# One wait moved by two tiles, a weight split moved by four blocks, and two writes moved off a boundary

## The chip, the cores and the metric

The kernel runs on one core of a Trainium2 chip. The metric is the time of one execution on the device in microseconds (us). A core has five engines with an instruction queue each: TensorE (PE), VectorE (DVE), ScalarE (ACT), GpSimd (POOL) and SyncE (SP), which here issues transfers. Each queue runs in its written order; between queues there are only semaphores, and `wait_ge` holds its whole queue until a semaphore has counted far enough.

## The reference, cut to what matters

Eight sequences of 512 tokens with 256 channels go through two sublayers, each with its own modulation rows (shift, scale and gate) worked out from a condition vector per sequence.

```
h = layernorm(x) * (1 + ca) + sa
x = x + ga * mixer(h)
h = layernorm(x) * (1 + cb) + sb
x = x + gb * experts(h)

mixer:   p = h @ in_w.T;  h, gate = p halves of 512;  r = (conv(h) + conv_b) * silu(gate)
         m = silu(layernorm(r) @ fc_w.T + fc_b) @ cproj_w.T + cproj_b;  out = (m + r) @ out_w.T
experts: logits = h @ Wr.T + br;  the 2 best of 8 experts, softmax of their two logits as weights
         o_e = relu(h @ W1[e].T + b1[e]) @ W2[e].T + b2[e];  layernorm(h + sum of weight * o_e) * gamma + beta
```

## The kernel before

**Numbers.** Every large product is taken in three float16 passes: each operand is split in a high half (ScalarE's copy to float16) and a low half (VectorE's difference), and TensorE adds high by high, high by low and low by high in float32 (`three`, lines 281 to 283).

**Mixer stage, 0 to about 409 us.** One block is one sequence of 512 tokens, in four tiles of 128 (SUB). The loop `run(engine, body)` is written once for each engine. Iteration i works on three blocks at a time: the front of block i (projection, gate, convolution, fc), the middle of block i-1 (out_proj, x1 = x + mixer) and the routing of block i-2 (second layer norm, router logits, the top two, the places in the lists). Iterations 0, 1, 2, 6 and 7 are written out, 3 to 5 are a hardware loop. The order of the work is the order written by hand in each engine's `body`. In this document "block i" also means iteration i. On TensorE it is: h in four parts (proj_h; after two of them the spread of rstd), two parts of the gate, out_proj of tiles 0 and 1, turn_h2 (transposes of the rows h2 of block i-2), out_proj of tile 2, logits, out_proj of tile 3, the other two parts of the gate, ranks, conv, fc, turn_x of the next block, moments, the rest of fc.

**The names that the change touches.**

- `out_proj(b, j, front)` writes tile j into bank 7, 0, 1, 0 (OUT_BANK). Before tile 0 and before tile 2 it waits until ScalarE has stored the first part of the gate of the same iteration, which is read from bank 1. `o_tile` on VectorE evicts the tile, and `x1_add` on GpSimd adds x.
- `xn_norm(i+1)` on ScalarE normalizes the x of the next block ahead of the gates; when it is done SP may load x of block i+2 into the same buffer (L369), and VectorE's `ln1_stats(i+2)` (L830) reads that, between h2T_lo and the eviction of tile 2. Behind it stand ln2_stats and `top2` (to L1004), on which ranks waits.
- `h2_rows` on GpSimd (L509, L512) makes the rows h2 = xn2 * scale + shift, four tiles of two operations; turn_h2 waits for the last of them.
- `r_tile`, `r_lo`, `sq_add` on VectorE make r, its low half, and the sum over channels of its squares; `moments` (L1413 and on) waits for all low halves.
- `w_split(e)` makes the high (ScalarE, L695) and low (VectorE, L1111) float16 halves of expert e's weights from the staging buffer `stage_w` in four quarters (WQ = 4) of 128x1024; `w_next(e)` waits until those of the expert before are done and issues the load of the next two matrices into the same buffer, on ScalarE's queue. Expert 0's are loaded in iteration 2 on SP's queue.
- After the loop there is a tail in which only block 7's middle and the routing of blocks 6 and 7 are left: out_proj of block 7 (L1458), its rows h2 made by VectorE (`h2_last`), turn_h2, logits, top2, ranks, slots and the indirect writes of rows into the experts' lists (`scatter`, L495).
- `add_x1(b)` on GpSimd's queue adds the block x1 to the output in memory by an accumulating transfer of 512 KB. Two indirect scatters of zero rows (`filler`) are the first that count up `acc_added`, on which the first expert tile's accumulation waits.

**Expert stage, about 434 to 860 us.** For each expert the tokens of its list are worked on in tiles of 256: SP loads the rows (`load_rows`, L400), TensorE transposes them (L1626) and takes the two products, GpSimd adds the result to the sum in memory (L581). The first load needs all rows scattered (`lists_complete`). A last stage normalizes the sums and adds them to the output.

Of the kernel before, what the change touches and what calls it, by code (L numbers as in the profile page):

```python
# [32 lines left out]
P = 128  # L33
# [9 lines left out]
def adaln_kernel(nc, x, in_wT, convT, conv_b, ln_g, ln_b, fcT, fc_b, cproj, cproj_b, outT,  # L43
# [26 lines left out]
    with ExitStack() as ctx:  # L70
# [370 lines left out]
        def _(pool):  # L441
# [90 lines left out]
            pool.tensor_scalar(b2r[:, :, :], b2r[:, :, :], WS, None, ALU.mult).then_inc(S["b2_scaled"], 1)  # L532
            run(pool, body)
# [6 lines left out]
            add_x1(NB - 1)  # L540
# [5 lines left out]
            pool.tensor_copy(idcur[:, :], fill_id).then_inc(S["meta_used"], 1)  # L546
            pool.wait_ge(S["meta_used"], 1)
            pool.wait_ge(S["acc_filled"], 16)
            for j in range(TS):
                pool.indirect_dma_start(  # L550
                    out=moe_acc, out_offset=bass.IndirectOffsetOnAxis(ap=idcur[:, j:j + 1], axis=0),
                    in_=filler[:, j, 0:D], in_offset=None, compute_op=ALU.add).then_inc(S["acc_added"], 16)
            pool.wait_ge(S["tables_ready"], 1)

            def expert(e, first, n):
                b2e = b2r[:, e:e + 1, :]
# [43 lines left out]
        def _(act):  # L600
# [89 lines left out]
            def w_split(e):  # L690

                act.wait_ge(S["w_loaded"], (e + 1) * 32)
                for q in range(WQ):
# [9 lines left out]
            def body(i, front, mid, route, pre, pre2):  # L703
# [18 lines left out]
                if pre:  # L722
                    xn_norm(i + 1)
                if front:
                    gate(i, 0)
                    gate(i, 1)
# [20 lines left out]
                if isinstance(i, int) and i == 2:  # L747
                    w_split(0)
                    w_next(1)
# [10 lines left out]
            run(act, body)  # L760
            xn2_norm(NB - 2, 0)
# [63 lines left out]
        def _(dve):  # L825
# [280 lines left out]
            def w_split(e):  # L1106

                for q in range(WQ):
# [6 lines left out]
            def body(i, front, mid, route, pre, pre2):  # L1115
# [11 lines left out]
                if front:  # L1127
                    h_lo(i, 3)
                if mid:
# [21 lines left out]
                if front:  # L1151
# [4 lines left out]
                    sq_add(i, 1)  # L1156
                    r_tile(i, 2)
                    r_tile(i, 3)
                    r_lo(i, 2)
# [14 lines left out]
                if isinstance(i, int) and i == 2:  # L1174
                    w_split(0)


# [52 lines left out]
            for j in range(2):  # L1230
# [3 lines left out]
            top2(b - 1)  # L1234
            for j in range(2, SUB):
                o_tile(b, j)
                x1_last(b, j)
            for j in range(2, SUB):
                ln2_stats(b, j)
            ln2_aggr(b)  # L1240
            chain_x1_last()
            slots(b - 1)
# [99 lines left out]
        def _(pe):  # L1342
# [106 lines left out]
            def out_proj(b, j, front):  # L1449
# [4 lines left out]
                elif front:  # L1454
                    pe.wait_ge(S["gate_done"], (b + 1) * KI + 1)
# [14 lines left out]
            def turn_h2(b):  # L1470

                rows = h2x_last if isinstance(b, int) and b == NB - 2 else h2x
                pe.wait_ge(S["row_done"], (b + 1) * SUB)
# [238 lines left out]
```

## Time and profile before

| what | us |
|---|---|
| runs shown | 886.9 to 889.25, median 888.34 of 3 |
| the profiled execution, its own time | 888.68 |
| its span, first to last instruction | 886.9 |
| TensorE busy | 725.6 (82%) |
| VectorE busy | 531.2 (60%) |
| GpSimd busy | 391.1 (44%) |
| ScalarE busy | 351.5 (40%) |

The profile is of one execution. Busy shares are averages over stages with different limits, so a stage's price is read from its own stretch. In rows of a timeline the columns are the start, the length, the engine, the line, the operation and its tiles and count; in brackets stands the idle time of that engine just before, and who ended it.

### The profile page before, as it was taken

To read this page: it belongs to the slowest core of one execution; us is meant where nothing else is said; L and a number is where in the kernel's file an instruction comes from. 1 tells how busy PE (TensorE), PEld (TensorE's weight loads), DVE (VectorE), ACT (ScalarE), POOL (GpSimd) and SP (SyncE) were. 2 spreads that over 40 slices of the span, in tenths; PEclk is the share of its full clock that TensorE was granted. 3 is DMA by queue.
4 is the path that set the end of the run, shared out by engine and by line. 5 is a ranking of instruction groups with operands and counts; after the bars stand their busy time and mean duration, and the time that the engine had idled before them with its cause. 6 is when DMAs were issued, how large, how long until landed. Compare 5 with 4: busy or idle time off the path is not lost.

```text
span 886.9 us, 18386 instructions
## 1 busy us (share of the span) xinstructions
PE 725.6 (82%) x6372; PEld 550.4 (62%) x6372; DVE 531.2 (60%) x1275; ACT 351.5 (40%) x694; POOL 391.1 (44%) x478
## 2 busy tenths in 40 slices
PE   6478989698989899651399989999999999999800
PEld 3144546364645556341298879998889998899700
DVE  5555466765748475766175855556765555755564
ACT  4224262726354434412153533335533333533344
POOL 1200123435455454717345455556555555555521
PEclk9689999999999999885599999999999999999955
DMA  7530507533444431315653453323553332333388
GB/s 258 130 52 0 102 6 221 150 125 77 122 110 94 84 102 44 103 37 207 167 136 50 129 139 48 50 45 48 144 143 52 51 52 38 48 59 48 83 244 147
DMA packets 76906, 87.41 MB, mean 99 GB/s; under 512 B 16168, under 2 KB 67640, under 8 KB 76736
## 3 DMA queue, kind: packets, MB, share of 16 engines
q1 hardware_dynamic: 48576, 45.44, 19.0%
q0 software_dynamic: 19104, 26.75, 17.9%
q10 hardware_dynamic: 9184, 14.68, 5.1%
q8 instruction: 23, 0.38, 0.2%
q14 instruction: 19, 0.16, 0.1%
HBM read 53.45 MB, written 37.59 MB: 103 GB/s over the span
## 4 chain that ended last, share of the span: by engine, by line
PE 55%; DVE 12%; issue 9%; ACT 9%; DMA 6%; POOL 5%; SPq 2%; ACTq 1%; DVEq 0%; POOLq 0%
PE bank L281 17%; PE bank L282 16%; PE bank L283 16%; POOL expert_lists L495 2%; DVE weight_pool L1111 2%; PE bank L1626 2%; ACT front_pool L609 1%; DVE r_sb L932 1%; ACT xn L665 1%; DMA front_pool<-in_x 1%; PE bank L1403 1%; DMA moe_sum<-y_w,idcur 1%; POOL x L475 1%; ACT hT L626 1%; DMA weight_pool<-in_W2T 1%
## 5 line engine op out<-in xcount | busy, mean ns | idle before, releaser
L794 ACT ACTIVATE r_sb<-bank,b1c 128x256 f32<-128x256 f32 x288 | 119.4, 473 | 235.6 <-PE bank L283 227.8
L581 POOL DMA_INDIRECT moe_sum<-y_w,idcur x72 | 118.1, 1641 | 167.4 <-DVE y_w L1300 147.9
L281 PE MATMUL bank<-xmT,weight_pool 128*128 128x256 f16 x400 | 109.9, 275 | 1.6 <-DVE xmT L1272 1.6
L282 PE MATMUL bank<-xmT,weight_pool 128*128 128x256 f16 x400 | 109.9, 275 | 0.0
L283 PE MATMUL bank<-xmT,weight_pool 128*128 128x256 f16 x400 | 109.8, 275 | 0.0
L281 PE MATMUL bank<-weight_pool,rT 128*128 128x256 f16 x400 | 109.0, 273 | 0.1
L282 PE MATMUL bank<-weight_pool,rT 128*128 128x256 f16 x400 | 109.0, 273 | 0.0
L283 PE MATMUL bank<-weight_pool,rT 128*128 128x256 f16 x400 | 109.0, 273 | 0.0
L1289 DVE TENSOR_TENSOR rT<-r_sb,rT 128x512 f16<-128x512 f32 x144 | 100.4, 697 | 5.0
L1287 DVE CAST rT<-r_sb 128x512 f16<-128x512 f32 x144 | 62.9, 437 | 60.9 <-ACT r_sb L794 58.0
L1300 DVE SCALAR_TENSOR_TENSOR y_w<-bank,wcur,b2w 128x256 f32<-128x256 f32 x72 | 31.5, 478 | 92.8 <-PE bank L283 85.2
L475 POOL TENSOR_TENSOR x<-tmp,front_pool 128x256 f32<-128x256 f32 x28 | 20.3, 726 | 131.6 <-DVE tmp L960 131.6
L495 POOL DMA_INDIRECT expert_lists<-h2x,slot_u x56 | 59.5, 1063 | 24.9 <-issue 15.2
L281 PE MATMUL bank<-xT,in_w 128*128 128x512 f16 x128 | 50.3, 393 | 17.8 <-DVE hT L925 17.4
L281 PE MATMUL bank<-front_pool,rT 128*128 128x256 f16 x176 | 48.7, 277 | 2.9 <-DVE rT L1289 2.9
L282 PE MATMUL bank<-xT,in_w 128*128 128x512 f16 x128 | 50.3, 393 | 0.0
L283 PE MATMUL bank<-xT,in_w 128*128 128x512 f16 x128 | 50.0, 391 | 0.0
L283 PE MATMUL bank<-front_pool,rT 128*128 128x256 f16 x176 | 48.8, 277 | 0.0
L282 PE MATMUL bank<-front_pool,rT 128*128 128x256 f16 x176 | 48.7, 277 | 0.0
L281 PE MATMUL bank<-xmT,front_pool 128*128 128x256 f16 x176 | 48.0, 273 | 0.0
L283 PE MATMUL bank<-xmT,front_pool 128*128 128x256 f16 x176 | 48.0, 273 | 0.0
L282 PE MATMUL bank<-xmT,front_pool 128*128 128x256 f16 x176 | 48.0, 273 | 0.0
(262 smaller groups left out, 1778.7 us busy)
## 6 DMA issues: line engine op xcount, KB each, us to landing
xm<-expert_lists SPq DMA_DIRECT2D x37, 256.0 KB
front_pool<-in_x SPq DMA_DIRECT2D x16, 512.0 KB, 3.7
weight_pool<-in_W1T ACTq DMA_DIRECT2D x7, 1024.0 KB, 5.0
weight_pool<-in_W2T ACTq DMA_DIRECT2D x7, 1024.0 KB, 8.6
out_x<-modulation_rows SPq DMA_DIRECT2D x8, 512.0 KB, 10.4
out_x<-x POOLq DMA_DIRECT2D x8, 512.0 KB, 5.9
moe_sum<-h2x SPq DMA_DIRECT2D x7, 512.0 KB, 4.7
expert_lists<-filler SPq DMA_DIRECT2D x8, 264.0 KB, 2.3
```

The source lines that it names most:

```text
L281: pe.matmul(ps, sh, mh, start=first, stop=False)
L282: pe.matmul(ps, sh, ml, start=False, stop=False)
L283: return pe.matmul(ps, sl, mh, start=False, stop=last)
L475: pool.tensor_tensor(x1[:, j, :], tmp[:, j, :], xr[:, j, :], ALU.add).then_inc(S["x1_done"], 1)
L495: pool.indirect_dma_start(out=gathered, out_offset=bass.IndirectOffsetOnAxis(ap=slot_u[:, k, j:j + 1], axis=0), in_=rows[:, j, :], in_offs ...
L581: pool.indirect_dma_start(out=moe_acc, out_offset=bass.IndirectOffsetOnAxis(ap=idcur[:, j:j + 1], axis=0), in_=y_w[:, j, :], in_offset=Non ...
L794: act.activation(hf[:, c, :], bank[c // 2][:, (c % 2) * T:(c % 2 + 1) * T], ACT.Relu, bias=b1c[:, e * KF + c:e * KF + c + 1], scale=1 / WS)\
L1111: dve.scalar_tensor_tensor(out=split_of[e % 3][:, 1, c], in0=stage_w[:, c], scalar=WS, in1=split_of[e % 3][:, 0, c], op0=ALU.mult, op1=ALU ...
L1287: dve.tensor_copy(hm[:, 0, 2 * q:2 * q + 2, :], pair).then_inc(S["hm_hi"], 1)
L1289: dve.tensor_tensor(hm[:, 1, 2 * q:2 * q + 2, :], pair, hm[:, 0, 2 * q:2 * q + 2, :], ALU.subtract).then_inc(S["hm_lo"], 1)
L1300: dve.scalar_tensor_tensor(out=y_w[:, j, :], in0=bank[4 + j][:, 0:D], scalar=wcur[:, j:j + 1], in1=b2w[:, j, :], op0=ALU.mult, op1=ALU.add ...
L1626: mm = pe.transpose(bank[6][:, o:o + P], xm[:, j, k * P:(k + 1) * P], ident[:, :])
```

## The change

Seven edits: out_proj's wait for the gate stands before tile 2 only; expert 0's split is taken out of the end of iteration 2 and put in halves (two quarters each) into iterations 6 and 7, ahead of the gates on ScalarE and behind the last low half of h on VectorE; expert 1's load is issued after the loop; the sum of squares of channel part 1 is taken after r's tiles 2 and 3; in the tail the logits and ranks of block 6 come one out_proj tile sooner, VectorE's order of evictions, top2 and slots follows that, and block 7's rows are transposed row tile by row tile as they are made; the filler scatters are issued before the loop; the addition of the last x1 is issued ahead of expert 1.

```diff
@@ GpSimd's queue @@
+            pool.tensor_copy(idcur[:, :], fill_id).then_inc(S["meta_used"], 1)
+            pool.wait_ge(S["meta_used"], 1)
+            pool.wait_ge(S["acc_filled"], 16)
+            for j in range(TS):
+                pool.indirect_dma_start(
+                    out=moe_acc, out_offset=bass.IndirectOffsetOnAxis(ap=idcur[:, j:j + 1], axis=0),
+                    in_=filler[:, j, 0:D], in_offset=None, compute_op=ALU.add).then_inc(S["acc_added"], 16)
             run(pool, body)
...
             scatter(NB - 1, h2x)
-            add_x1(NB - 1)
             pool.wait_ge(S["b2_scaled"], 1)
             pool.wait_ge(S["row_stored"], 16 * NB)
-            pool.tensor_copy(idcur[:, :], fill_id).then_inc(S["meta_used"], 1)
-            pool.wait_ge(S["meta_used"], 1)
-            pool.wait_ge(S["acc_filled"], 16)
-            for j in range(TS):
-                pool.indirect_dma_start(
-                    out=moe_acc, out_offset=bass.IndirectOffsetOnAxis(ap=idcur[:, j:j + 1], axis=0),
-                    in_=filler[:, j, 0:D], in_offset=None, compute_op=ALU.add).then_inc(S["acc_added"], 16)
...
             def expert(e, first, n):
+                if e == 1:
+                    add_x1(NB - 1)
@@ ScalarE's queue @@
-            def w_split(e):
+            def w_split(e, quarters=range(WQ)):
...
                 if pre:
                     xn_norm(i + 1)
+                if isinstance(i, int) and i >= NB - 2:
+                    w_split(0, range((i - NB + 2) * (WQ // 2), (i - NB + 3) * (WQ // 2)))
                 if front:
                     gate(i, 0)
...
                     xT_split(i + 1)
-                if isinstance(i, int) and i == 2:
-                    w_split(0)
-                    w_next(1)
...
             run(act, body)
+            w_next(1)
             xn2_norm(NB - 2, 0)
@@ VectorE's queue @@
                 if front:
                     h_lo(i, 3)
+                if isinstance(i, int) and i >= NB - 2:
+                    w_split(0, range((i - NB + 2) * (WQ // 2), (i - NB + 3) * (WQ // 2)))
                 if mid:
                     o_tile(i - 1, 0)
...
                     r_lo(i, 1)
-                    sq_add(i, 1)
                     r_tile(i, 2)
                     r_tile(i, 3)
+                    sq_add(i, 1)
                     r_lo(i, 2)
...
                         chain(i)
-                if isinstance(i, int) and i == 2:
-                    w_split(0)
@@ VectorE, tail @@
             h2T_lo(b - 1)
-            for j in range(2):
+            o_tile(b, 0)
+            x1_last(b, 0)
+            ln2_stats(b, 0)
+            top2(b - 1)
+            o_tile(b, 1)
+            x1_last(b, 1)
+            ln2_stats(b, 1)
+            slots(b - 1)
+            for j in range(2, SUB):
                 o_tile(b, j)
                 x1_last(b, j)
                 ln2_stats(b, j)
-            top2(b - 1)
-            for j in range(2, SUB):
-                o_tile(b, j)
-                x1_last(b, j)
-            for j in range(2, SUB):
-                ln2_stats(b, j)
             ln2_aggr(b)
             chain_x1_last()
-            slots(b - 1)
             h2_last(b)
@@ TensorE's queue @@
                 elif front and j == 1:
                     pe.wait_ge(S["h_lo"], (b + 2) * KI)
-                elif front:
+                elif front and j == 2:
                     pe.wait_ge(S["gate_done"], (b + 1) * KI + 1)
@@ TensorE, turn_h2 of the last block @@
+                    for j in range(SUB):
+                        pe.wait_ge(S["row_done"], b * SUB + j + 1)
+                        for k in range(KD):
+                            mm = pe.transpose(bank[6 + k][:, j * P:(j + 1) * P], rows[:, j, k * P:(k + 1) * P],
+                                              ident[:, :])
+                            if j == SUB - 1:
+                                mm.then_inc(S["h2T_ps"], 1)
+                    return
@@ TensorE, tail @@
             out_proj(NB - 1, 0, False)
+            logits(NB - 2)
             out_proj(NB - 1, 1, False)
-            logits(NB - 2)
             out_proj(NB - 1, 2, False)
+            ranks(NB - 2)
             out_proj(NB - 1, 3, False)
-            ranks(NB - 2)
             turn_h2(NB - 1)
```

## Rows read from the trace of the kernel before

**Rows 1.** Window of the expert stage: each engine's busy us (count), then granted clock.
```profile
434.00:860.00 426.00, 399.29 (x3604) 355.14 (x3604) 253.54 (x461) 167.50 (x364) 222.55 (x253) 0.97 0.39 82
```

**Rows 2.** Lines of TensorE: busy, mean ns, idle before and its releaser.
```profile
L1458 PE MATMUL bank<-bias_rows,ones 33*128 33x256 f16 x32 | 9.3, 290 | 18.5 <-ACT gate_sb L631 18.5
```

**Rows 3.** Timeline of TensorE: the gate's waits, block 4, and block 7's wait.
```profile
90.98 0.28 PE L1458 MATMUL bank<-bias_rows,ones 33*128 33x256 f16 x1 [2.21 <-ACT gate_sb L631]
...
219.64 0.28 PE L1458 MATMUL bank<-bias_rows,ones 33*128 33x256 f16 x1 [3.23 <-ACT gate_sb L631]
...
224.11 1.04 PE L1482 MATMUL bank<-ident,h2x 128*128 128x128 f32 x8
...
232.72 0.18 PE L1503 MATMUL bank<-chosen,before 128*128 128x32 f16 x1
...
242.68 0.18 PE L1413 MATMUL bank<-before,ones 128*128 128x8 f16 x1 [0.72 <-DVE rT L937]
...
340.96 0.28 PE L1458 MATMUL bank<-bias_rows,ones 33*128 33x256 f16 x1 [1.23 <-ACT gate_sb L631]
```

**Rows 4.** Timeline of ScalarE in block 4: the first two gates.
```profile
219.00 1.06 ACT L631 ACTIVATE gate_sb<-bank 128x512 f32<-128x512 f32 x2
```

**Rows 5.** Timeline of VectorE in blocks 4 and 7.
```profile
226.58 1.40 DVE L830 BATCH_NORM_STATS2 bn<-front_pool 128x6 f32<-128x256 f32 x4
...
231.94 0.19 DVE L1004 TENSOR_TENSOR chosen<-onehot 128x32 f16<-128x32 f32 x1
...
338.47 1.62 DVE L949 TENSOR_TENSOR sT<-s_f,sT 128x512 f16<-128x512 f32 x2 [0.43 <-ACT sT L657]
```

**Rows 6.** Timeline of GpSimd: blocks 1, 4 and 7, and the boundary.
```profile
94.98 0.72 POOL L475 TENSOR_TENSOR x<-tmp,front_pool 128x256 f32<-128x256 f32 x1 [62.44 <-DVE tmp L960]
...
218.85 0.72 POOL L512 TENSOR_TENSOR h2x<-h2x,rt_row 128x256 f32<-128x256 f32 x1
...
339.53 1.14 POOL L509 TENSOR_TENSOR h2x<-xn,rt_row 128x256 f32<-128x256 f32 x1 [0.59 <-ACT xn L665]
...
424.20 1.66 POOL L550 DMA_INDIRECT moe_sum<-filler,idcur  x1 [0.28 <-POOL idcur L546]
```

**Rows 7.** Timeline of SP's DMA queue: block 4, and the boundary.
```profile
219.28 0.38 SPq L369 DMA_DIRECT2D front_pool<-in_x  x1
...
427.92 0.68 SPq L400 DMA_DIRECT2D xm<-expert_lists  x1
...
435.22 0.55 SPq L400 DMA_DIRECT2D xm<-expert_lists  x1
```

**Rows 8.** DMA view: block 4's x load (us to landing); busy tenths, 435:440.
```profile
front_pool<-in_x SPq DMA_DIRECT2D x1, 512.0 KB, 4.5
...
DMA  0000000000009363689997724120001000000000
```

**Rows 9.** Timelines of ScalarE and VectorE at the end of block 2.
```profile
159.05 3.88 ACT L695 ACTIVATE weight_pool<-weight_pool 128x1024 f16<-128x1024 f32 x4
...
163.31 4.63 DVE L1111 SCALAR_TENSOR_TENSOR weight_pool<-weight_pool 128x1024 f16<-128x1024 f32 x4
```

**Rows 10.** Windows by block: blocks 3 and 4, columns as in rows 1.
```profile
161.10:207.90 46.80, 38.61 (x338) 22.59 (x337) 32.41 (x88) 21.19 (x38) 21.18 (x27) 0.93 0.45 137
207.90:249.20 41.30, 36.98 (x338) 22.35 (x337) 27.47 (x83) 19.41 (x36) 20.02 (x26) 0.96 0.40 99
```

**Rows 11.** Windows behind block 1's gate wait, and behind moments of 2 and 3.
```profile
91.00:97.00 6.00, 6.00 (x38) 4.14 (x38) 0.42 (x1) 0.40 (x1) 0.72 (x1) 0.72 0.77 150
...
158.50:164.50 6.00, 6.00 (x32) 3.03 (x32) 4.70 (x20) 4.41 (x5) 3.37 (x3) 1.00 0.47 103
203.70:209.70 6.00, 6.00 (x22) 2.44 (x23) 3.99 (x18) 0.86 (x3) 3.37 (x3) 0.72 0.48 102
```

**Rows 12.** Timeline of TensorE: block 7's transposes, and expert 0's first rows.
```profile
401.04 1.97 PE L1482 MATMUL bank<-ident,h2x 128*128 128x128 f32 x8 [9.95 <-DVE h2x L1017]
...
433.95 1.09 PE L1626 MATMUL bank<-ident,xm 128*128 128x128 f32 x4 [25.06 <-DMA xm<-expert_lists]
```

More of the change, by code:

```diff
@@ L688, in mixer_weights_hi @@
                 split_hi(fc_w[:, 0, :], gfc_f, 1.0)
-            def w_split(e):
+            def w_split(e, quarters=range(WQ)):
                 act.wait_ge(S["w_loaded"], (e + 1) * 32)
-                for q in range(WQ):
+                for q in quarters:
                     c = slice(q * (WE // WQ), (q + 1) * (WE // WQ))
@@ L1104, in mixer_weights_lo, with w_split @@
                 dve.drain().then_inc(S["w_lo"], 1)
-            def w_split(e):
-                for q in range(WQ):
+            def w_split(e, quarters=range(WQ)):
+                for q in quarters:
                     c = slice(q * (WE // WQ), (q + 1) * (WE // WQ))
@@ L1472, in turn_h2 @@
                 rows = h2x_last if isinstance(b, int) and b == NB - 2 else h2x
-                pe.wait_ge(S["row_done"], (b + 1) * SUB)
                 if isinstance(b, int) and b == NB - 1:
                     pe.wait_ge(S["h2T_lo"], b * KD)
-                else:
-                    pe.wait_ge(S["bc_done"], b + 2)
-                    if not (isinstance(b, int) and b == NB - 2):
-                        pe.wait_ge(S["t_done"], (b + 1) * SUB + 1)
+                    for j in range(SUB):
[6 more added lines that the diff above has]
+                    return
+                pe.wait_ge(S["row_done"], (b + 1) * SUB)
+                pe.wait_ge(S["bc_done"], b + 2)
+                if not (isinstance(b, int) and b == NB - 2):
+                    pe.wait_ge(S["t_done"], (b + 1) * SUB + 1)
                 for k in range(KD):
```

## The prediction

> **What bounds the kernel now.** I first read the waits of TensorE grouped by line, then the timelines of one block engine by engine, then windows by block, and last the end of the mixer. TensorE sets the time nearly everywhere: in the expert stage it is busy 399 of 426 us at a granted clock of 0.97 [rows 1], and no edit works inside that stage except one transfer. So I look for TensorE's idle time in the first 434 us. The reader should see three kinds. The first matmul of out_proj waits for the stored gate in each of blocks 1 to 7: seven waits, 18.5 us in all [rows 2], of them 2.2 us in block 1, 3.2 in block 4 (blocks 2, 5 and 6 repeat it within 0.04) and 1.2 in block 7 [rows 3]. Block 3 lasts 46.8 us where block 4 lasts 41.3 [rows 10], because four quarters of expert 0's split, 3.9 us on ScalarE and then 4.6 on VectorE [rows 9], stand ahead of its first evictions. And at the end TensorE waits 9.95 us for the last rows of h2 and 25.1 us for expert 0's first rows [rows 12].
>
> **The gate wait.** I take block 4. Without the wait out_proj's first tile starts 3.23 us earlier, at 216.4 [rows 3]. Its bank 7 is free: the block's projection could not have started before its last reader was through. Two tiles took 4.47 us (219.64 to 224.11 [rows 3]), so turn_h2 comes at 220.9. What it needs from GpSimd, the last h2 row, is there at 219.57 [rows 6]: 1.3 us of cover. The transposes take 1.0 us, and tile 2, where the wait now stands, starts at about 221.9. ScalarE stores the first gate at about 219.6, half way through two that take 1.06 us from 219.00 [rows 4]: 2.3 us of cover. So the wait is gone, not moved.
>
> What is late next is VectorE. Its statistics of the next x started at 226.58 [rows 5] and would now be reached at 223.35. The x they read is loaded only after ScalarE's normalization; the load is issued at 219.28 and lands 4.5 us later [rows 7, 8], at 223.8. That is 0.45 us late, with tile 2's eviction and the top-2 chain queued behind it. The chain ended at 232.13 [rows 5], so it ends at 229.35, and ranks wants it at 232.72 - 3.23 = 229.49 [rows 3]. It just fits, but I deduct the 0.45, as later tasks of the same queue have no more room.
>
> **sq_add behind r_tile 2 and 3.** moments waits 0.72 us for the last low half of r [rows 3]. The addition and its own wait for a square stood ahead of the r tile on VectorE. Behind it, the addition fills the gap in which ScalarE converts that tile, so VectorE loses only about half of what it had stood for. Nothing to 0.72 us per block; I take 0.3, in blocks 0 to 6.
>
> Together a full block gains 3.23 + 0.3 - 0.45 = 3.1 us (2.7 to 3.6). Block 0 gives 0.3; block 1, which has no routing, 2.2 + 0.3 = 2.5; block 2 3.2 + 0.3 - 0.4 = 3.1; block 4 and 5 together 6.2. Block 3 becomes a block like 4: 46.8 - 41.3 + 3.1 = 8.6.
>
> **Expert 0's split in blocks 6 and 7.** A quarter costs 0.97 us on ScalarE and 1.16 on VectorE [rows 9]. In block 6, by block 4's clock, ScalarE's two quarters take the gates' place at 219.00 [rows 4], behind the normalization, and end at 221.0; the gates behind them are stored at 221.6 and 222.1, early enough for tile 2. VectorE cannot start its first quarter before 220.05 and ends the second at 222.4; queued behind are the evictions of out_proj, and turn_h2 waits for the first of them, until 222.85 in place of 224.11. So block 6 keeps 1.3 us of its 3.2, with sq_add 1.6 (0.8 to 2.5). In block 7 there is no normalization, so the quarters take its place and VectorE ends its two at about the time at which turn_h2 would come; of 1.23 us [rows 3] I keep 1.1 at most. Here VectorE's quarters run beside GpSimd's last h2 rows. An addition of GpSimd took 1.14 us instead of 0.72 when VectorE's subtraction of two operands, itself stretched to 1.62 us for two, was running [rows 5, 6]. With such a clash turn_h2 waits longer for GpSimd; I take 0.5, between 0 and 1.1.
> The Trainium skill (SBUF — State Buffer, "SBUF: two separate sides") says why: the port pair that VectorE and GpSimd share is an exclusive lock, taken by a VectorE operation with two SBUF inputs against a GpSimd operation that reads SBUF. By that rule, with both quarters ahead of both GpSimd operations, block 7 would give about 0.1; without it 1.1.
>
> **The end of the mixer.** The order of VectorE's last evictions changes, but the normalization of block 7 is still behind the same four tiles: slots(6) is moved ahead of the chain by about as much as it stood behind it. I cost this at nothing (-0.5 to +0.5). The last transposes take 1.97 us after the last row [rows 12]; row by row, only two of the eight remain behind it, 0.5 us, so 1.0 to 1.5 is saved; I take 1.0.
>
> **Off the boundary.** The first rows of expert 0 are issued at 427.92 and reach TensorE at 433.95, 6.0 us; the next load, issued at 435.22, has moved its bytes by 438, some 2.8 us [rows 7, 8, 12]. The difference, 3.2 us, is traffic beside it: the addition of x1, two filler scatters and expert 2's weights. The first two go, the weights stay. 0.5 to 4.5, as the lists too may be complete sooner; I take 2.5. The filler's two scatters in the prologue, and the wait ahead of them, fall into GpSimd's 62 idle us before its first x1 addition at 94.98; one took 1.66 us [rows 6]. Cost nothing, and about 3.5 us if that stretch were full. The x1 addition at expert 1 is one issue and one transfer; TensorE's stage has no wait on it. If the next tile's accumulation is held behind it, once, that is some 4.5 us, as for x's load of 512 KB [rows 8]; I take nothing. Expert 1's load on ScalarE's queue after block 7 costs two issues (0.4 to 0.7 us each on SP [rows 7]) ahead of a normalization that GpSimd, still at its scatters, is not yet ready for.
>
> Sum: 0.3 + 2.5 + 3.1 + 8.6 + 6.2 + 1.6 + 0.5 + 1.0 + 2.5 = 26.3 us.
>
> **The clock.** Behind the gate waits of blocks 1 and 2 the granted clock falls to its lower level, 1.2 GHz: 6 us at 0.72 [rows 11] cost 6 x 0.28 = 1.7 us each (block 2 as block 1). Without the idle time ahead I expect both gone. After moments, with its 0.7 us wait and its short matmuls, the same stretch stands in blocks 1 and 3 to 7 (0.72), but not in block 2 (1.00) [rows 11]. Which blocks have it after the change I can't derive; I leave the six and give block 2 one too: 3.4 - 1.7 = 1.7 us gained. Bounds: two more such stretches would be 3.4 lost, all gone 10 more gained.
>
> That makes 28.0 us. The profiled execution took 888.7 us (span 886.9, 1.8 around it), 0.3 above the median of the runs: 888.3 - 28.0 = 860.3, say 860.
>
> **Rivals.** (1) VectorE or GpSimd takes the place of the gate. The two covers of 0.1 and 1.3 us are thin: if x lands, or the h2 rows are stored, 1.5 us later than I work out, each of blocks 2 to 6 loses that, 7.5 us, and block 7 and the boundary give nothing (3 us): 871. The thin cover speaks for it, against it that x's load and GpSimd's rows start from events ahead of the removed wait, which keep their time within the block.
> (2) The clock gives back more: the stretches after moments vanish as they did in block 2, four to six of 1.7 us: 850 to 853. For it, sq_add and the gate wait take idle time out; against it, most of moments' short matmuls stay.
> (3) Nothing moves: the later waits take all back. Then block 4 would still be 41.3 us, 888. Only the split's move could hide like this; five blocks with 3 us of bare waiting speak against it.
> (4) Slower: the granted clock stays at its lower level in the expert stage, which now begins at another moment. At half speed, each us there costs half a us; from 2 x (28.0 + 2.7) = 61 us at the lower level the kernel is slower by over 0.3%, say 893 at 65 us. The 0.97 over 426 us [rows 1] is against it.
>
> **How the numbers follow.** My sum as it stands, 853 to 868: 0.60. Rival 1, 868 to 880: 0.20. Rival 2, 845 to 853: 0.14. Rival 3: 0.03; rival 4: 0.03. The likeliest gives 860. The bounds of the terms (gate blocks 2.7 to 3.6, block 6, 7, the boundary and the clock) make 848 to 870; to take in most of rival 1 the range is 849 to 874. Faster or slower by 0.3%, 2.7 us, is about what a measurement here can tell from no change: faster 0.95, same 0.03, slower 0.02 (rival 4 partly ends within 0.3%).
>
> **What would show it.** In the profile of the changed kernel the wait for the gate on out_proj's first matmul is gone and does not stand at the third tile; a full block lasts 38.2 us, block 3 too; in block 6 turn_h2 waits about 2 us for the first eviction. If ln1_stats waits for x by much more than 0.5 us, or ranks for the top-2 chain, rival 1 holds. The wait for expert 0's rows shrinks by 2 to 3 us. Blocks at 36.5 us with a clock of 1.00 mean rival 2. The prediction is wrong if the expert stage is not 426 us within 3, or if the first 434 us shrink by less than 20.

## The result, and the profile after

The changed kernel takes 852.8 us (median of 4 runs, 851.2 to 856.0) where the kernel before took 888.8 (4 runs, 886.9 to 890.0): a ratio of 0.9604, 95% interval 0.9574 to 0.9634, which is 32.5 to 37.9 us less. The prediction said 860 (849 to 874). The profiled execution took 854.07 us, span 852.3, so 34.6 less than that of before.

The first view is that of TensorE's lines (busy, mean of one, idle before and its releaser), after the change:

```profile
L1458 PE MATMUL bank<-bias_rows,ones 33*128 33x256 f16 x32 | 9.2, 286 | 0.0
L1413 PE MATMUL bank<-before,ones 128*128 128x8 f16 x8 | 1.4, 178 | 1.3 <-DVE rT L938 1.1
L1489 PE MATMUL bank<-ident,h2x 128*128 128x128 f32 x48 | 6.3, 274 | 2.6 <-DVE tmp L961 1.9 <-POOL h2x L512 0.6
```

The 18.5 us of [rows 2] are 0.0. The last row is what is new: 2.6 us ahead of turn_h2, in blocks 6 and 7. Next, TensorE in block 4:

```profile
194.75 0.28 PE L1458 MATMUL bank<-bias_rows,ones 33*128 33x256 f16 x1
...
199.22 1.04 PE L1489 MATMUL bank<-ident,h2x 128*128 128x128 f32 x8
200.19 0.28 PE L1458 MATMUL bank<-bias_rows,ones 33*128 33x256 f16 x1
...
217.16 0.18 PE L1413 MATMUL bank<-before,ones 128*128 128x8 f16 x1
217.20 0.94 PE L1419 MATMUL bank<-ones,rT 128*128 128x1 f16 x32
218.49 1.05 PE L1423 MATMUL bank<-ones_f,sq 128*128 128x1 f32 x8 [0.35 <-DVE sq L860]
```

No bracket stands at tile 0 (194.75), at turn_h2, or at tile 2 (200.19), where the wait now is. The 0.72 us ahead of moments in [rows 3] is gone too, whole.

To sum up the mixer I take the window from conv of block 1 to conv of block 7, which holds the same 2,023 matmuls in both kernels (TensorE's busy time is the first number behind the window's length; the seventh is the granted clock). Before, then after:

```profile
104.30:354.30 250.00, 222.81 (x2023) 134.28 (x2022) 161.97 (x452) 118.07 (x216) 109.50 (x143) 0.95 0.41 105
```

```profile
98.40:320.80 222.40, 217.23 (x2023) 133.13 (x2023) 159.75 (x452) 118.18 (x216) 110.59 (x143) 0.97 0.44 109
```

Length less busy time is idle time. Of the 27.6 us saved here, 22.0 are idle time (27.2 to 5.2) and 5.6 are the same matmuls at a higher granted clock. The split by stage, from the conv starts and the first rows of expert 0:

| stretch | before | after | saved | predicted |
|---|---|---|---|---|
| start to conv of block 0 | 45.0 | 43.6 | 1.4 | 0 |
| to conv of block 1 | 59.3 | 54.8 | 4.5 | 4.2 |
| to conv of block 7 | 250.0 | 222.4 | 27.6 | 20.3 |
| to expert 0's first rows on TensorE | 79.7 | 75.3 | 4.4 | 3.5 |
| to the end | 452.9 | 456.2 | -3.3 | 0 |

A full block lasts 37.2 us (170.9 to 208.1 and 208.1 to 245.3); 38.2 was forecast. Conv of block 0 begins anywhere from 43.2 to 45.5 us over all the kernels here, with and without edits, so the 1.4 us of the start are scatter. The expert stage became 3.3 us longer, as no step said.

### The profile page after: what moved, and what is told of

Same layout as the page of the kernel before. It is cut to its first block, busy times and chain, and to the rows that moved or that the text cites. A ratio compares the mean times of both kernels' runs of the same rounds, so it can differ in the third digit from the quotient of the medians.

```text
span 852.3 us, 18386 instructions
## 1 busy us (share of the span) xinstructions
PE 722.3 (85%) x6372; PEld 550.6 (65%) x6372; DVE 529.0 (62%) x1275; ACT 351.5 (41%) x694; POOL 389.8 (46%) x478
## 4 chain that ended last, share of the span: by engine, by line
PE 59%; DVE 13%; issue 8%; DMA 6%; ACT 5%; POOL 5%; SPq 2%; DVEq 1%; POOLq 0%; ACTq 0%
PE bank L281 18%; PE bank L282 17%; PE bank L283 17%; DVE r_sb L933 2%; PE bank L1633 2%; PE bank L1403 1%; DMA front_pool<-in_x 1%; DMA weight_pool<-in_W2T 1%; DVE sq L860 1%; DMA moe_sum<-y_w,idcur 1%; POOL x L475 1%; DVE weight_pool L1112 1%; ACT xn L666 1%; DVE fin_st L1310 1%; DVE rT L938 1%
## 5 line engine op out<-in xcount | busy, mean ns | idle before, releaser
L475 POOL TENSOR_TENSOR x<-tmp,front_pool 128x256 f32<-128x256 f32 x28 | 20.3, 726 | 105.5 <-DVE tmp L961 105.5
L281 PE MATMUL bank<-xT,in_w 128*128 128x512 f16 x128 | 49.6, 388 | 12.4 <-DVE hT L926 11.8
L282 PE MATMUL bank<-xT,in_w 128*128 128x512 f16 x128 | 49.5, 387 | 0.0
L283 PE MATMUL bank<-xT,in_w 128*128 128x512 f16 x128 | 49.3, 385 | 0.0
```

The lines of the kernel that those rows point to most:

```text
L281: pe.matmul(ps, sh, mh, start=first, stop=False)
L282: pe.matmul(ps, sh, ml, start=False, stop=False)
L283: return pe.matmul(ps, sl, mh, start=False, stop=last)
L475: pool.tensor_tensor(x1[:, j, :], tmp[:, j, :], xr[:, j, :], ALU.add).then_inc(S["x1_done"], 1)
```

## The experiments

The theory after the result: each edit is worth the idle time of TensorE that it takes away, and the edits add up; what the sum lacked is sq_add's true size, and lower-clock stretches that go with the idle time. Rivals: the missing part comes from the split's place or from the boundary; or the clock's part belongs to no edit. The boundary and the x1 addition were then taken apart further. The intervals reach 2 to 3 us to each side, so smaller differences are read from the profiles, one execution of each kernel.

| kernel | median us (range, runs) | ratio to before, 95% |
|---|---|---|
| e1_gate | 866.7 (865.0 to 869.4, 6) | 0.9752 (0.9725 to 0.9779) |
| e2_split | 889.1 (883.0 to 891.7, 12) | 0.9999 (0.9976 to 1.0022) |
| e3_boundary | 886.9 (880.8 to 890.8, 12) | 0.9967 (0.9945 to 0.9989) |
| e4_sq | 877.6 (875.3 to 880.3, 6) | 0.9878 (0.9849 to 0.9908) |
| e5_tail | 886.8 (880.8 to 891.5, 12) | 0.9980 (0.9958 to 1.0003) |
| e6_x1_at_7 | 851.2 (850.3 to 858.1, 6) | 0.9599 (0.9564 to 0.9633) |
| e7_split_late | 854.9 (851.0 to 856.7, 6) | 0.9620 (0.9591 to 0.9649) |
| e8_gate_back | 880.1 (877.4 to 883.1, 6) | 0.9904 (0.9875 to 0.9934) |
| e9_place | 852.5 (848.4 to 855.3, 6) | 0.9588 (0.9565 to 0.9611) |
| e10_hold | 848.5 (843.7 to 852.5, 6) | 0.9558 (0.9526 to 0.9589) |
| e11_sq_back | 861.1 (860.4 to 865.8, 6) | 0.9708 (0.9684 to 0.9732) |
| e12_hold_only | 849.1 (846.1 to 850.7, 6) | 0.9563 (0.9537 to 0.9590) |

The first five are the kernel before with one edit of the change. The kernel before took 888.4 us beside e1 to e4, 888.1 beside e5 to e8 and beside e9 to e11, and 887.8 beside e12. Alone, the five bring 21.6 - 0.7 + 1.5 + 10.8 + 1.3 = 34.5 us, and the whole change 36.0; this hides that an edit's worth depends on the others, as e2 and e8 show.

**e1_gate**, the wait for the gate alone:

```
-                elif front:
+                elif front and j == 2:
                     pe.wait_ge(S["gate_done"], (b + 1) * KI + 1)
```

> The kernel before with out_proj's wait for the gate moved to the third tile, and nothing else. Theory A (the wait is gone, not moved, and the blocks shorten by it): 18.5 us of waits go, 2.2 + 3.2 + 2.2 + 3 x 3.2 + 1.2, and the two stretches of lower clock behind the waits of blocks 1 and 2 with them: 17 to 22 us faster, blocks 4 and 5 at 37.9 us each, no wait of TensorE on ranks or turn_h2 above 0.5 us. Rival 1 (VectorE or GpSimd takes the gate's place): 8 to 14 us faster, with a wait of 1 us or more in each of blocks 3 to 6 ahead of turn_h2 or ranks.

21.6 us less, by medians. TensorE's lines:

```profile
L1458 PE MATMUL bank<-bias_rows,ones 33*128 33x256 f16 x32 | 9.1, 283 | 0.0
L1413 PE MATMUL bank<-before,ones 128*128 128x8 f16 x8 | 1.4, 178 | 5.3 <-DVE rT L937 5.3
```

The whole gate wait goes, and moments keeps its 5.3 us. The window from conv of block 1 to 7 is 232.40 long with 222.75 busy: all 17.6 us are idle time, none is clock. The lower clock has moved. Behind out_proj's first tile it is 1.00 over 6 us in each of blocks 1 to 7, here and in all eight profiles without the wait, while each of the six with it has 0.72 or less in at least two blocks. But behind moments, whose wait is still there, it is now 0.72 or less in each of blocks 1 to 6, block 2 included.

**e2_split**, the halves of expert 0's split in blocks 6 and 7 alone (and expert 1's load behind the loop):

```
+                if isinstance(i, int) and i >= NB - 2:
+                    w_split(0, range((i - NB + 2) * (WQ // 2), (i - NB + 3) * (WQ // 2)))
...
-                if isinstance(i, int) and i == 2:
-                    w_split(0)
-                    w_next(1)
```

> The kernel before with expert 0's split alone taken out of block 2 and put in halves into blocks 6 and 7. Theory A (the split costs where it stands): block 3 falls from 46.8 to 41.3 us, 5.5 gained; in blocks 6 and 7 ScalarE's two quarters stand ahead of the gate on which out_proj's first tile still waits, so those waits grow by 1.9 us each, and the halves on VectorE hide behind them: 1.0 to 2.5 us faster in all. Rival (the halves are hidden in blocks 6 and 7): 5 us faster.

No difference. TensorE's gate waits in blocks 6 and 7, 3.20 and 1.23 us before:

```profile
298.77 0.39 PE L1458 MATMUL bank<-bias_rows,ones 33*128 33x256 f16 x1 [5.09 <-ACT gate_sb L631]
...
341.59 0.28 PE L1458 MATMUL bank<-bias_rows,ones 33*128 33x256 f16 x1 [3.12 <-ACT gate_sb L631]
```

Block 3's wait of 4.89 us is gone, but ScalarE's quarters now stand ahead of the gates, and with the wait still at tile 0 they lengthen it by 1.9 us twice. Block 3's own gate wait grows too, from 2.24 to 3.24 us, so the idle time from conv of block 1 to 7 stays what it was (27.3 us, 27.2 before). Busy time there is 224.33, 1.5 us more, which is within what equal mixers differ by (shown under e4). The split's move is worth nothing without the gate's.

**e3_boundary**, the filler ahead of the loop and the x1 addition at expert 1 alone:

```
+            pool.tensor_copy(idcur[:, :], fill_id).then_inc(S["meta_used"], 1)
...
-            add_x1(NB - 1)
...
+                if e == 1:
+                    add_x1(NB - 1)
```

> The kernel before with the filler scatters put ahead of the loop and the last x1 addition put ahead of expert 1. Theory A (the x1 addition moves its cost): the wait of TensorE for expert 0's first rows shrinks by 2.5 to 3.5 us, but in expert 1 the weight load, issued about 8 us behind the x1 addition, lands later, and the tile after it takes 1.5 to 2.5 us longer: 0.5 to 2 us faster. Rival (the prediction's own: the addition is free in the expert stage): 2.5 to 3.5 us faster, all tiles of the expert stage as long as before.

The wait for expert 0's first rows is 21.74 us, 3.3 shorter than in [rows 12], yet the kernel gains only 1.5. The rest is given back behind the issue at expert 1 (e6): from the first rows to the end it takes 456.2 us, 452.9 before.

**e4_sq**, sq_add of channel part 1 behind r's tiles 2 and 3 alone:

```
-                    sq_add(i, 1)
                     r_tile(i, 2)
                     r_tile(i, 3)
+                    sq_add(i, 1)
```

> The kernel before with the first sum of squares taken behind r's tiles 2 and 3, and nothing else. Theory A (the whole wait ahead of moments goes): 0.5 to 0.7 us in each of blocks 0 to 6, 3 to 5 us faster, and the wait on the last low half of r is under 0.15 us in blocks 1 to 6. The prediction's size: 0.3 us per block, 2 us. Which blocks show a stretch of lower clock behind moments may change, 1.7 us each, in both.

10.8 us less, the largest surprise. TensorE's line of moments, then the window from conv of block 1 to 7:

```profile
L1413 PE MATMUL bank<-before,ones 128*128 128x8 f16 x8 | 1.4, 178 | 1.3 <-DVE rT L937 1.0
```

```profile
101.90:342.50 240.60, 218.92 (x2023) 133.67 (x2022) 159.30 (x452) 118.05 (x216) 109.01 (x143) 0.96 0.44 110
```

Of 9.4 us saved in this window 5.5 are idle time, mainly 3.6 ahead of moments in six blocks and 2.2 because VectorE reaches block 3's split sooner and TensorE waits 2.68 us for it instead of 4.89. The other 3.9 are clock, and of these one pair of profiles can't say how much is the edit's. The edits of e3 and e5 leave the instructions in this window as they were, and their windows, e3 and then e5, are:

```profile
103.99:354.79 250.80, 223.58 (x2024) 135.46 (x2024) 161.79 (x452) 118.08 (x216) 109.20 (x143) 0.95 0.41 105
```

```profile
104.26:357.91 253.65, 226.34 (x2025) 136.76 (x2024) 161.88 (x452) 118.12 (x216) 109.48 (x143) 0.93 0.41 104
```

With 222.81 in the kernel before, equal work differs by 3.5 us of busy time.

**e5_tail**, the order in the tail and the transposes row tile by row tile alone:

```
             out_proj(NB - 1, 0, False)
+            logits(NB - 2)
             out_proj(NB - 1, 1, False)
-            logits(NB - 2)
...
```

> The kernel before with the edits of the tail alone: logits and ranks of block 6 one out_proj tile sooner, VectorE's order, and block 7's rows transposed as they are made. The prediction: 1.0 us faster (0.5 to 1.5), from the transposes. Theory A from the changed kernel's trace (the rows themselves come later, as top2, slots and all four statistics now stand ahead of block 7's normalization): the last row 0.3 to 0.7 us later behind turn_h2 of block 6, the low half of h2T 0.2 to 0.6 us sooner, 0 to 0.6 us faster in time. Both are within what this measurement can tell from none, so the profile decides.

Within the measurement of no change. From turn_h2 of block 6 to expert 0's rows it takes 54.6 us (381.83 to 436.41) where before took 55.7 (378.26 to 433.95): 1.1 us, lost among larger scatter.

**e6_x1_at_7**, the changed kernel with the last x1 addition ahead of expert 7:

```
-                if e == 1:
+                if e == 7:
                     add_x1(NB - 1)
```

> The changed kernel with the last x1 addition ahead of expert 7 in place of expert 1. Theory A (at expert 1 it collides with a weight load that the very next tile waits for): the tile of 16.9 us falls back to about 14.9, 1.5 to 3 us faster than the changed kernel, 849.5 to 851.5. Rival (the load is late for another reason, or expert 7 has a price of its own): within 0.7 us of the changed kernel.

1.6 us below the changed kernel in medians. The ratios (0.9599 and 0.9604) do not tell the two apart, but the profiles do: from the first rows to the end it takes 455.0 to 456.7 us in the five kernels with the x1 addition at expert 1, and 452.8 to 453.6 in eight with it elsewhere (e6: 453.5). The ninth is e9, with 456.6, where the same matmuls ran 2.8 us longer. The timelines of the changed kernel (GpSimd, ScalarE, TensorE):

```profile
450.46 2.00 POOL L503 DMA_DIRECT2D out_x<-x  x1
...
459.36 0.50 ACTq L304 DMA_DIRECT2D weight_pool<-in_W2T  x1
...
470.19 2.01 ACT L696 ACTIVATE weight_pool<-weight_pool 128x1024 f16<-128x1024 f32 x2 [5.35 <-DMA weight_pool<-in_W2T]
...
479.65 0.28 PE L281 MATMUL bank<-front_pool,rT 128*128 128x256 f16 x1 [4.12 <-DVE rT L1289]
```

And e6:

```profile
456.91 0.50 ACTq L304 DMA_DIRECT2D weight_pool<-in_W2T  x1
...
465.79 3.90 ACT L696 ACTIVATE weight_pool<-weight_pool 128x1024 f16<-128x1024 f32 x4 [3.41 <-DMA weight_pool<-in_W2T]
...
475.26 0.28 PE L281 MATMUL bank<-front_pool,rT 128*128 128x256 f16 x1 [3.11 <-DVE rT L1289]
```

With the x1 addition of 512 KB ahead of it, ScalarE starts the split 10.8 us after the issue of the load (459.36 to 470.19), without it 8.9 (456.91 to 465.79). These are expert 4's weights, loaded from the end of expert 1 on and split within expert 2's first tile. Expert 1 has one tile here, so ScalarE's queue comes to that split one tile after the issue and waits; the activations of expert 2's next tile stand behind it, and TensorE waits for them (rT). The wait on TensorE differs by 1.0, since the tiles before it also ran at another clock; the three tiles that end there last 41.1 us in the changed kernel and 38.8 in e6 (39.0 before).

**e7_split_late**, the changed kernel with the halves of blocks 6 and 7 behind the halves of h2's transposes on both engines:

```
-                if isinstance(i, int) and i >= NB - 2:
-                    w_split(0, range((i - NB + 2) * (WQ // 2), (i - NB + 3) * (WQ // 2)))
...
+                if isinstance(i, int) and i >= NB - 2:
+                    w_split(0, range((i - NB + 2) * (WQ // 2), (i - NB + 3) * (WQ // 2)))
```

> The changed kernel with the two halves of expert 0's split put behind the evictions of tiles 0 and 1 and the high and low halves of h2T on VectorE, and behind the first two gates and h2T on ScalarE. Theory A (the halves cost because turn_h2 waits for the first eviction and for GpSimd's rows behind them): the waits of 1.9 us in block 6 and 0.6 us in block 7 go, and with the first the stretch of lower clock behind it: 2 to 4 us faster than the changed kernel. Rival (the halves only move the wait, to the eviction of tile 2 and the top-2 chain): within 1 us.

The waits of 1.92 and 0.64 us are gone, and the time is not lower. In block 7 the late half delays slots of block 5 and with it GpSimd's chain:

```profile
346.19 1.54 PE L1489 MATMUL bank<-ident,front_pool 128*128 128x128 f32 x6 [4.92 <-POOL front_pool L512]
```

That wait is 3.11 us in the changed kernel. Two further waits of block 7 grew too (fc 1.55 to 2.93, spread of rstd 0 to 1.93).

**e8_gate_back**, the changed kernel with the wait back ahead of tile 0:

```
-                elif front and j == 2:
+                elif front:
                     pe.wait_ge(S["gate_done"], (b + 1) * KI + 1)
```

> The changed kernel with the wait for the gate put back ahead of out_proj's first tile, and everything else as changed. Theory A (the prices add up): what the wait alone gains in the kernel before it also costs here, plus 2 us in each of blocks 6 and 7, where the split now stands ahead of the gate: 20 to 25 us slower than the changed kernel, 873 to 878. Rival (without the wait the other edits would have gained more by themselves): under 15 us slower.

27.3 us above the changed kernel, more than the 21.6 of e1. TensorE's line, then the window from conv of block 1 to 7:

```profile
L1458 PE MATMUL bank<-bias_rows,ones 33*128 33x256 f16 x32 | 9.8, 305 | 23.3 <-ACT gate_sb L632 23.3
```

```profile
101.00:347.50 246.50, 222.74 (x2023) 135.94 (x2022) 160.08 (x452) 118.08 (x216) 110.17 (x143) 0.94 0.41 98
```

23.3 us of waiting, since blocks 6 and 7 wait 5.08 and 3.12 as in e2, and 5.5 us more busy time than in the changed kernel.

**e9_place**, e6 with the first half of the split in block 6 as in e7 and the second half in the tail:

```
+                if isinstance(i, int) and i == NB - 2:
+                    w_split(0, range(WQ // 2))
...
+            w_split(0, range(WQ // 2, WQ))
+            w_next(1)
```

> The changed kernel with the x1 addition ahead of expert 7, and expert 0's split placed where its engines have nothing urgent: the first two quarters in block 6 behind ScalarE's and VectorE's halves of h2's transposes, the last two (and the issue of expert 1's load) in the tail, ahead of the first eviction there. If the half splits of blocks 6 and 7 cost what their waits show (1.92 us on turn_h2 in block 6, 0.64 in block 7) and nothing else, both waits are gone, the wait for GpSimd in the tail stays at 3.1, and with the 2 us of the x1 addition the time is 847 to 851 us. If the work is only pushed on to the next wait (the tail's first eviction, or expert 1's weights later at its split), the tail's waits grow by 2 to 3 us and the time is that of the changed kernel with the x1 addition ahead of expert 7, 851 to 854.

Both waits are gone, the wait for GpSimd stays at 3.11, and still the time is 852.5. The profile gives a part of the reason. First e9, then the next kernel, e10, whose mixer has the same instructions:

```profile
99.90:321.90 222.00, 219.01 (x2027) 133.31 (x2026) 157.05 (x450) 116.28 (x214) 109.36 (x143) 0.96 0.44 109
...
259.00:265.00 6.00, 6.00 (x22) 2.43 (x21) 3.21 (x18) 0.60 (x1) 3.35 (x3) 0.73 0.52 104
```

```profile
98.80:319.00 220.20, 217.24 (x2023) 132.73 (x2022) 157.16 (x450) 116.27 (x214) 108.69 (x143) 0.97 0.46 110
...
259.00:265.00 6.00, 6.00 (x32) 3.01 (x30) 4.43 (x19) 1.59 (x4) 3.15 (x3) 1.00 0.56 114
```

Idle time fell from 5.2 to 3.0 us in both, as wanted. But the busy time of the same work is 219.0 in one execution and 217.2 in the other: behind the moments of blocks 5 and 6 the clock was 0.72 to 0.73 in e9 and 1.00 in e10, behind those of block 2 the other way round. The net of one such stretch, 1.8 us, is nearly as much as the 2.2 us that the edit can bring. The expert stage of e9's execution lost another 2.8 us of clock; it was the slowest of e9's six (855.3), so why the median is no lower stays open.

**e10_hold**, e9 with ScalarE's wait for expert 0's first rows ahead of expert 2's load:

```
             w_split(1)
+            act.wait_ge(S["xm_loaded"], 16)
             w_next(2)
```

> The kernel of the run before it, and ScalarE issues expert 2's load (2 MB) only when the first rows of expert 0 have landed. In the changed kernel these rows take 3.4 us from issue to TensorE, and the last scatters 5 us to be complete; in the kernel before 6.0 and 5.6. If traffic of the weights beside them is part of that, the wait for the first rows is 1 to 3 us shorter, and so is the time. If the rows take this long by themselves the wait stays within 0.5 us. If expert 2's weights then land too late for their split, a wait of several us stands in expert 0's first tiles and the time is 3 to 8 us above the run before it.

The fastest kernel, 848.5. The wait for the first rows is 18.35 us, 3.3 shorter than e9's 21.64, and expert 0's tiles show no new wait. TensorE waits 4.73 us for GpSimd ahead of turn_h2 of block 6, where e9 with the same instructions has 3.11. That is no loss by the edit: behind block 7's moments the clock was 0.74 here and 0.51 in e9, so TensorE came there sooner and waited longer. turn_h2 starts 23.4 us after conv of block 7 here and 23.1 in e9: in this stretch GpSimd sets the time, not the clock.

**e11_sq_back**, the changed kernel with sq_add back ahead of r's tiles 2 and 3:

```
+                    sq_add(i, 1)
                     r_tile(i, 2)
                     r_tile(i, 3)
-                    sq_add(i, 1)
```

> The changed kernel with the sum of squares of channel part 1 put back ahead of r's tiles 2 and 3. The prediction's size: 0.3 us in each of seven blocks, 2 us above the changed kernel, 855. Theory now: the wait ahead of moments comes back whole, 0.5 to 0.7 us in each of seven blocks, 4.5 us, and with it stretches of the lower clock of 1.7 us each behind it, none to three: 4.5 to 10 us above, 857 to 863.

8.3 us above the changed kernel. TensorE's line, then the window from conv of block 1 to 7:

```profile
L1413 PE MATMUL bank<-before,ones 128*128 128x8 f16 x8 | 1.4, 178 | 5.2 <-DVE rT L938 5.2
```

```profile
98.80:328.40 229.60, 221.09 (x2023) 134.19 (x2022) 162.24 (x452) 118.13 (x216) 111.13 (x143) 0.96 0.43 106
```

Against the changed kernel this window is 7.2 us longer: 3.3 of idle time and 3.9 of clock.

**e12_hold_only**, e6 with the wait of e10 and the split as the change has it:

```
             w_split(1)
+            act.wait_ge(S["xm_loaded"], 16)
             w_next(2)
```

> The changed kernel with the x1 addition ahead of expert 7 (851.2 us) and ScalarE's wait for expert 0's first rows ahead of expert 2's load; the split stays as the change put it, in halves in blocks 6 and 7. If the 3.3 us that the first rows came sooner belong to the weights' traffic alone, the wait for them is 18 to 19 us as in the run with both, and the time is 848 us (845 to 850), the two waits of blocks 6 and 7 (1.9 and 0.6) costing little. If the split's place was part of that gain, the time is 2.5 us more, 850 to 852.

849.1: the hold alone gives the gain, and where the halves stand is worth nothing that can be measured. The boundary, changed kernel (GpSimd's last scatter, SP, TensorE) and then e12:

```profile
386.52 0.96 POOL L495 DMA_INDIRECT expert_lists<-h2x,slot_u  x1 [0.30 <-issue]
...
392.69 0.68 SPq L400 DMA_DIRECT2D xm<-expert_lists  x1
...
396.07 1.09 PE L1633 MATMUL bank<-ident,xm 128*128 128x128 f32 x4 [21.83 <-DMA xm<-expert_lists]
```

```profile
386.71 0.96 POOL L495 DMA_INDIRECT expert_lists<-h2x,slot_u  x1 [0.30 <-issue]
...
389.56 0.68 SPq L400 DMA_DIRECT2D xm<-expert_lists  x1
...
392.91 1.08 PE L1634 MATMUL bank<-ident,xm 128*128 128x128 f32 x4 [18.48 <-DMA xm<-expert_lists]
```

From the end of the last scatter to the issue of the rows' load it takes 5.2 us (387.48 to 392.69) in the changed kernel and 1.9 (387.67 to 389.56) in e12, and SP waits there for the scatters alone; from that issue to TensorE 3.4 in both. So the weights' load delays the scatters' completion and not the rows. The Trainium skill (DMA: Bandwidth & Descriptors, "Issuing engines are not separate DMA queues") says that transfers started from ScalarE, SyncE and GpSimd run on the same 16 DMA engines and interleave; the run agrees, 3.3 us. Against the changed kernel e12 is 3.7 us lower in medians, each beside its own runs of before; the intervals of the two ratios, 0.9537 to 0.9590 and 0.9574 to 0.9634, overlap a little, so the sum of both edits rests on the profile more than on the times.

## Why the prediction was right or wrong

**The gate wait: right.** It is gone and not moved, with the covers where they were put (e1: all 17.6 us of its window are idle time). The deduction of 0.45 us for x landing late was wrong: x is issued at 197.69 in block 4, and VectorE's statistics read it at 201.69 with no idle time (SP's queue and VectorE, changed kernel):

```profile
197.69 0.38 SPq L369 DMA_DIRECT2D front_pool<-in_x  x1
...
201.69 1.40 DVE L831 BATCH_NORM_STATS2 bn<-front_pool 128x6 f32<-128x256 f32 x4
```

The transfer took 3.8 us by the DMA view, at most 4.0 by these rows, where the row of before had 4.5. Over blocks 2 to 5 that is 1.8 us.

**sq_add: the term that was mis-sized most.** "Nothing to 0.72 us per block; I take 0.3." The wait ahead of moments goes whole, 0.5 to 0.7 us per block: 3.6 us in the window's six blocks (e4), not 1.8. The argument let the addition hold VectorE for half its time in its new place; it fits whole into the gap in which ScalarE converts the tile, for nothing of it is left ahead of moments in blocks 1 to 6, and the upper bound was the right value. Block 0, for which 0.3 was counted, had no such wait. With the clock it is worth 8 to 11 us (e11, e4) of the 36.

**Block 3** gave 9.6 (46.8 to 37.2), not 8.6: 4.89 of waiting for the split, 2.24 of gate, 0.7 of sq_add, and about 1.7 for one lower-clock stretch, which the difference of two windows contained without the text saying so (busy 38.61 and 36.98 [rows 10]). The missing 1.0 is the same as in every full block: sq_add and the landing of x.

**Blocks 6 and 7: right.** turn_h2 waits for the first eviction in block 6 as forecast (about 2 us), and for GpSimd in block 7:

```profile
274.05 1.06 PE L1489 MATMUL bank<-ident,h2x 128*128 128x128 f32 x8 [1.92 <-DVE tmp L961]
...
311.85 1.09 PE L1489 MATMUL bank<-ident,h2x 128*128 128x128 f32 x8 [0.64 <-POOL h2x L512]
```

GpSimd and then VectorE just ahead of the second wait:

```profile
307.66 0.73 POOL L512 TENSOR_TENSOR h2x<-h2x,rt_row 128x256 f32<-128x256 f32 x1
308.34 1.79 POOL L509 TENSOR_TENSOR h2x<-xn,rt_row 128x256 f32<-128x256 f32 x1
310.21 1.59 POOL L512 TENSOR_TENSOR h2x<-h2x,rt_row 128x256 f32<-128x256 f32 x1
...
308.32 2.89 DVE L1112 SCALAR_TENSOR_TENSOR weight_pool<-weight_pool 128x1024 f16<-128x1024 f32 x2 [0.26 <-ACT weight_pool L696]
```

GpSimd's addition takes 0.73 us right ahead of VectorE's quarters and 1.59 beside them; the quarters are stretched too, from 1.16 to 1.45 each. (The 1.14 us of [rows 6] that the prediction calls an addition are the multiplication of L509.) Block 7 kept 0.6 of its 1.23 us. The Trainium skill's rule of the exclusive lock (SBUF — State Buffer, "SBUF: two separate sides") agrees with these rows: the two quarters and the two operations of GpSimd beside them last 3.48 us together (308.32 to 311.80), hardly less than the 3.77 that they would take one after another (2 x 1.16 + 0.72 + 0.73). The 0.6 lies between the 0.1 that the prediction made of the rule, with both quarters first, and the 1.1 without it.

**The tail: 1.0 forecast,** 1.1 alone (e5), 0.4 in the whole, where from turn_h2 of block 6 the last row comes 0.6 us later than before.

**The boundary: 3.1 instead of 2.5.** From the issue to TensorE 6.03 us became 3.38. The two transfers named, x1 and the filler, were moved together (e3 too), so their shares are not shown. That the weights stay and cost too was right, but they sit in the scatters' completion (e12).

**The x1 addition at expert 1: wrong.** "I take nothing", since TensorE's stage had no wait on it. It has none by a semaphore, but the transfer shares the DMA with a load of weights for which ScalarE, and behind it TensorE, then waits: about 2 us (e6). It is a cost through a shared engine, and I looked for a wait. With 1.3 us of clock it made the expert stage 3.3 us longer, so by the prediction's own sign, an expert stage that is not 426 us within 3, it was wrong here.

**The clock: the sign right, the size not.** The stretches behind the gate waits of blocks 1 and 2 are gone, as said:

```profile
86.64:92.64 6.00, 6.00 (x52) 4.74 (x52) 2.46 (x7) 2.71 (x6) 1.45 (x2) 1.00 0.52 119
120.38:126.38 6.00, 6.00 (x52) 4.85 (x52) 2.53 (x6) 4.59 (x10) 4.53 (x6) 1.00 0.32 93
```

Predicted were 1.7 us net on top of the block 3 stretch; busy time fell by 5.6 from conv of block 1 to 7 and by 1.7 (48.62 to 46.96) between conv of block 0 and 1, 7.3 in all where 3.4 were in the sum. Behind that it rose again, by 3.4 us (31.13 to 34.54) to expert 0's first rows and by 1.3 in the expert stage; of the 3.4, 1.6 stand between moments of block 7 and the next turn_h2 and cost nothing, as the wait for GpSimd there shrank instead, from 4.93 to 3.11. Of the rivals, 1 shows nowhere (no wait for x or for the top two), 3 not at all, and 4 not: the granted clock of the expert stage is 0.94 before and after. Rival 2 held in part: behind moments the clock is still 0.72 to 0.73 in blocks 2, 3 and 4 and 0.50 in block 7 (0.72 before), and 1.00 in blocks 0, 1, 5 and 6. After the change, blocks 2 to 5 and 7:

```profile
145.00:151.00 6.00, 6.00 (x22) 2.39 (x23) 3.42 (x17) 0.35 (x2) 3.36 (x3) 0.72 0.49 102
183.00:189.00 6.00, 6.00 (x21) 2.38 (x20) 3.21 (x18) 0.60 (x1) 3.39 (x3) 0.73 0.51 107
220.50:226.50 6.00, 6.00 (x23) 2.57 (x22) 3.25 (x16) 0.64 (x2) 3.13 (x3) 0.72 0.55 111
257.00:263.00 6.00, 6.00 (x31) 3.01 (x30) 4.30 (x19) 1.61 (x4) 3.52 (x4) 1.00 0.42 88
...
333.80:339.80 6.00, 6.00 (x18) 2.56 (x17) 4.40 (x15) 0.00 (x0) 5.31 (x6) 0.50 1.01 328
```

Which edit brings the rest is not settled. Busy time in the window is 222.8 with the gate edit alone (e1), 218.9 with sq_add alone (e4), 222.7 with all but the gate edit (e8), 221.1 with all but sq_add (e11), and 217.2 to 219.2 in six profiles with both (the changed kernel, e6, e7, e9, e10, e12). Both seem to be needed for all of it, but each kernel was profiled once, and equal mixers differ by up to 1.8 us with both edits and 3.5 with neither (222.81, 223.58, 226.34).

So the time lies 7 us below the forecast: 1.8 (sq_add), 1.8 (landing) and 3.9 (clock) missed on one side, 3.3 on the other (the expert stage: some 2 of x1, 1.3 of clock), and the rest is the start, the boundary and the scatter of runs. That misses of both signs partly cancel is luck. The 852.8 lie just under the band of the sum (853 to 868, chance 0.60) and just within that of rival 2 (845 to 853, 0.14), whose mechanism held only in part.

## What to carry to other kernels

A wait goes without a trace where everything behind it has its own early start; check the cover of each next waiter, and take an edit's interactions from the queue: the split's move was free only once the gates it delays were no longer waited for early. An addition that stands ahead of the last producer of a waiting engine can be worth its whole wait, as here: take less only if a row shows what else holds the producer. Transfers have no free place: look what is in flight when one is issued and when that is needed, hold back large loads while a small chain of transfers is on the path, and put small bulk writes where no load is awaited.

## What the runs showed of the hardware

The same instructions take 1.8 to 3.5 us more or less in a mixer of 220 to 250 us from one execution to the next, by stretches at 1.2 GHz: busy time 217.24 and 219.01 (e10, e9), 217.26 and 219.01 (e6, e12), and 222.81, 223.58 and 226.34 (before, e3, e5). Taking away the idle time ahead of one group of matmuls took the lower clock from behind that group in every block (1.00 in all eight profiles), but with idle time left at moments it came back there (e1). A load of 2 MB put the completion of indirect scatters off by 3.3 us but left the load of rows behind them at 3.4 us from issue to TensorE; an accumulating write of 512 KB put the landing of a 2 MB load of weights off by 1.9.
